# Moving the rotary products of an attention layer onto VectorE, straight from PSUM

### What does this kernel compute?

```python
# x: 2 x 1024 x 256, 16 query heads, 4 key/value heads of 128, window of 64
h = layernorm(x) * (1 + ca) + sa
q, k, v = h @ Wq + bq, h @ Wk + bk, h @ Wv + bv
def rope(x):                       # on q and k
    xe, xo = x[..., 0::2], x[..., 1::2]
    re = xe * cos - xo * sin
    ro = xe * sin + xo * cos
    return stack([re, ro], -1).reshape(x.shape)
scores = q @ k.T / sqrt(128)       # causal, at most 64 back
x = x + ga * (softmax(scores) @ v @ Wo + bo)
h = layernorm(x) * (1 + cb) + sb
x = x + gb * moe(h)                # 8 experts, top 2, 256 -> 512 -> 256
```

### What does the change do?

VectorE makes the sine product from the other half of the PSUM bank, in two instructions of 64 partitions each, ahead of the cosine product. ScalarE's two copies and GpSimd's sine product are removed, and GpSimd adds for every query and key. The signs of the sine table change places, since the table is now read at the partitions of the source.

```diff
--- before.py
+++ after.py
@@ -80,14 +80,6 @@
 IN_AROT = [e for e in ORDER if e[0] in ("q", "k", "ln")]
 
 
-def rotated_by_pool(k, e):
-
-
-    return k < 0 or e[0] == "k" or all(other[0] != "k" for other in RING[k])
-
-
-ON_POOL = [e for k in sorted(RING) for e in RING[k] if e in ROPED and rotated_by_pool(k, e)]
-ON_VECTOR = [e for e in ROPED if e not in ON_POOL]
 NZ, NA = 3, 4
 
 
@@ -378,7 +367,7 @@
 
         def rotated(e):
 
-            return (s_rotated_pool, ON_POOL.index(e) + 1) if e in ON_POOL else (s_rotated, ON_VECTOR.index(e) + 1)
+            return s_rotated, ROPED_AT[e] + 1
 
         def split_done(n):
 
@@ -631,10 +618,7 @@
                     pe.wait_ge(s_small_in, SMALL_IN)
                     pe.wait_ge(s_pool_ready, POOL_READY)
                 if k % 4 == 0:
-                    pool_sums, vector_sums = all_rotated(max(("q", k + 3, 0), ("k", h, g), key=NTH.get))
-                    pe.wait_ge(s_rotated_pool, pool_sums)
-                    if vector_sums:
-                        pe.wait_ge(s_rotated, vector_sums)
+                    pe.wait_ge(s_rotated, all_rotated(max(("q", k + 3, 0), ("k", h, g), key=NTH.get)))
                 bank = score[k % 2]
                 mm(bank[:, :], ident_b[:, :], masks[:, 1 if t == 0 else 0, :], start=True, stop=False)
                 for blk in range(2):
@@ -823,19 +807,6 @@
                 if n in POOL_X:
                     act.wait_ge(s_expert_hi, n + 1)
                     A(xst(n), xst(n), ACT.Copy, scale=W_SCALE).then_inc(s_expert_scaled, 1)
-
-            def swap(e):
-
-                r, n = ROPED_AT[e], NTH[e]
-                act.wait_ge(s_ring_filled, n + 1)
-                if r >= NZ:
-                    before, value = rotated(ROPED[r - NZ])
-                    act.wait_ge(before, value)
-                col = bias_of(e)
-                z = zrot[:, r % NZ, :]
-                bank = ring[n % 2]
-                A(z[0:64], bank[64:P, :], ACT.Identity, bias=bias_c[64:P, col:col + 1])
-                A(z[64:P], bank[0:64, :], ACT.Identity, bias=bias_c[0:64, col:col + 1]).then_inc(s_swapped, 1)
 
             for k in slot_list():
                 if 0 <= k - 2 < UNITS:
@@ -861,9 +832,6 @@
                         last = A(exps[:, k % 2, j, :], score[k % 2][:, j * P:(j + 1) * P], ACT.Exp,
                                  bias=neg_max[:, k % 2, j:j + 1], accum_out=row_sum[:, k % 2, j:j + 1])
                     last.then_inc(s_exped, 1)
-                for e in RING.get(k, ()):
-                    if e[0] in "qk":
-                        swap(e)
                 if 0 <= k < UNITS:
                     act.wait_ge(s_summed, k + 1)
                     if k >= 2:
@@ -1081,7 +1049,15 @@
                 if kind in "kq":
                     col = bias_of(e)
                     half = (i if kind == "k" else i // PER_HALF) % 2
-                    dve.wait_ge(s_swapped, ROPED_AT[e] + 1)
+                    dve.wait_ge(s_ring_filled, n + 1)
+                    r = ROPED_AT[e]
+                    z = zrot[:, r % NZ, :]
+                    if r >= NZ:
+                        before, value = rotated(ROPED[r - NZ])
+                        dve.wait_ge(before, value)
+                    for to, at in ((slice(0, 64), slice(64, P)), (slice(64, P), slice(0, 64))):
+                        S_(z[to], bank[at, :], bias_c[at, col:col + 1], sin_s[at, half * 512:(half + 1) * 512],
+                           ALU.add, ALU.mult)
                     last = S_(product(e), bank[:, :], bias_c[:, col:col + 1],
                               cos_s[:, half * 512:(half + 1) * 512], ALU.add, ALU.mult)
                 elif kind == "v":
@@ -1108,14 +1084,6 @@
                         last = V.tensor_tensor(used_rows[:, :], bank[:, HALF * NX:(HALF + 1) * NX],
                                                used_rows[:, :], ALU.add)
                 last.then_inc(s_ring_freed, 1)
-
-            def rotate(e):
-                dve.wait_ge(s_turned, ROPED_AT[e] + 1)
-                dve.wait_ge(s_ring_freed, NTH[e] + 1)
-                before, value = free_for_sum(e)
-                dve.wait_ge(before, value)
-                to, a, z = sum_of(e)
-                V.tensor_tensor(to, a, z, ALU.add).then_inc(s_rotated, 1)
 
             def low(e):
                 dve.wait_ge(s_split_hi, SPLIT_AT[e] + 1)
@@ -1210,9 +1178,6 @@
                 if 0 <= k < UNITS:
                     dve.wait_ge(s_exped, k + 1)
                     V.reciprocal(inv_sum[:, k % 2, :], row_sum[:, k % 2, :]).then_inc(s_summed, 1)
-                for e in RING.get(k - 1, ()):
-                    if e in ON_VECTOR:
-                        rotate(e)
                 for e in RING.get(k - 2, ()):
                     if e in SPLIT_AT:
                         low(e)
@@ -1359,13 +1324,12 @@
 
             for k in slot_list():
                 for e in RING.get(k - 1, ()):
-                    if e in ON_POOL:
-                        pool.wait_ge(s_turned, ROPED_AT[e] + 1)
+                    if e in ROPED_AT:
                         pool.wait_ge(s_ring_freed, NTH[e] + 1)
                         before, value = free_for_sum(e)
                         pool.wait_ge(before, value)
                         to, a, z = sum_of(e)
-                        Q.tensor_tensor(to, a, z, ALU.add).then_inc(s_rotated_pool, 1)
+                        Q.tensor_tensor(to, a, z, ALU.add).then_inc(s_rotated, 1)
                 if 0 <= k < UNITS:
                     pool.wait_ge(s_summed, k + 1)
                     if k >= 2:
@@ -1373,14 +1337,6 @@
                     Q.tensor_tensor(probs[:, k % 2, ACT_HEADS:], exps[:, k % 2, ACT_HEADS:],
                                     inv_sum[:, k % 2, ACT_HEADS:].unsqueeze(2).to_broadcast([P, 4 - ACT_HEADS, P]),
                                     ALU.mult).then_inc(s_normalized, 1)
-                for e in RING.get(k, ()):
-                    if e in ROPED_AT:
-                        r = ROPED_AT[e]
-                        half = (e[1] if e[0] == "k" else e[1] // PER_HALF) % 2
-                        z = zrot[:, r % NZ, :]
-                        pool.wait_ge(s_swapped, r + 1)
-                        Q.tensor_tensor(z, z, sin_s[:, half * 512:(half + 1) * 512], ALU.mult
-                                        ).then_inc(s_turned, 1)
                 if k == -5:
                     pool.wait_ge(s_wq_lo, 2 * EC)
                     Q.memset(valx[:, 0, :], 0.0).then_inc(s_pool_ready, 1)
@@ -1456,7 +1412,7 @@
     tokens = (np.arange(ALL)[None, None, :] * P + p[:, None, None] + np.arange(TOPK)[None, :, None] * TOKENS)
     wide = lambda v: np.ascontiguousarray(np.broadcast_to(np.asarray(v, f32), (P, len(v))))
     return dict(
-        cos_t=np.vstack([cos, cos]), sin_t=np.vstack([-sin, sin]), mask_t=masks,
+        cos_t=np.vstack([cos, cos]), sin_t=np.vstack([sin, -sin]), mask_t=masks,
         ident=np.eye(P, dtype=f32), ident16=np.eye(P, dtype=np.float16), identb=bf16_bits(np.eye(P)),
         lower=np.triu(np.ones((P, P)), 1).astype(np.float16), tokens=tokens.astype(np.int32),
         bases=wide(np.arange(NX) * REGION), reverse=wide(NX - np.arange(NX)), slot_nos=wide(np.arange(SLOTS)))
```

More of the change, by code:

```diff
@@ L300, in layer_kernel @@
         s_ring_freed = sem("ring_freed")
-        s_swapped = sem("swapped")
-        s_turned = sem("turned")
         s_rotated = sem("rotated")
-        s_rotated_pool = sem("rotated_pool")
         s_split_hi = sem("split_hi")
@@ L392, in all_rotated @@
         def all_rotated(e):
-            upto = [o for o in ROPED if NTH[o] <= NTH[e]]
-            return sum(o in ON_POOL for o in upto), sum(o in ON_VECTOR for o in upto)
+            return sum(NTH[o] <= NTH[e] for o in ROPED)
         def arot_free(e):
@@ L479, in load_expert @@
                 elif n == 4:
-                    sp.wait_ge(s_rotated, len(ON_VECTOR))
-                    sp.wait_ge(s_rotated_pool, len(ON_POOL))
+                    sp.wait_ge(s_rotated, len(ROPED))
                 elif n == 6:
```

### What does the profiler show before the change?

How to read it: one execution, slowest core, us unless ns; L and a number is a source line. 1 busy time by engine, 2 the same in 40 slices (tenths; PEclk the granted TensorE clock), 3 DMA queues, 4 the chain that set the end, 5 groups by cost and what they waited for, 6 DMA issues and landing times.

```text
span 721.7 us, 12756 instructions
## 1 busy us (share of the span) xinstructions
PE 589.9 (82%) x3828; PEld 419.3 (58%) x3861; DVE 433.6 (60%) x801; ACT 434.9 (60%) x1127; POOL 359.7 (50%) x336
## 2 busy tenths in 40 slices
PE   3948899999999999999998975204999999999900
PEld 2415677787776766777776863202666666666600
DVE  5675657666767788657767479883333333333345
ACT  2647778998797987888896877530223323233231
POOL 1286667876576687577895415751122212222223
PEclk9979999999999999999999999556999999999965
DMA  8730020000100010200010626522111111111173
GB/s 324 241 81 0 1 59 1 2 1 1 37 16 2 1 45 16 59 1 1 16 46 1 217 104 226 188 96 81 42 49 50 51 58 46 57 55 47 37 221 128
DMA packets 34417, 48.87 MB, mean 68 GB/s; under 512 B 5181, under 2 KB 26047, under 8 KB 33728
## 3 DMA queue, kind: packets, MB, share of 16 engines
q1 hardware_dynamic: 30960, 39.85, 17.9%
q0 software_dynamic: 3408, 8.41, 3.3%
HBM read 32.63 MB, written 12.60 MB: 63 GB/s over the span
## 4 chain that ended last, share of the span: by engine, by line
PE 64%; DVE 16%; issue 5%; ACT 5%; POOL 3%; DMA 3%; SPq 2%; POOLq 0%; ACTq 0%; DVEq 0%
PE y L692 8%; PE score L651 6%; PE o_ps L674 6%; PE ring L536 4%; PE ring L537 4%; PE ring L538 4%; ACT exps L861 3%; PE score L536 3%; PE t_ps L662 3%; PE o_ps L536 2%; PE t_ps L745 2%; PE score L537 2%; PE score L538 2%; PE o_ps L537 2%; PE o_ps L538 2%
## 5 line engine op out<-in xcount | busy, mean ns | idle before, releaser
L861 ACT ACTIVATE exps<-score,neg_max 128x128 f32<-128x128 f32 x256 | 90.6, 366 | 65.4 <-DVE neg_max L1184 65.1
L1382 POOL TENSOR_TENSOR zrot<-zrot,sin_s 128x512 f32<-128x512 f32 x80 | 104.9, 1314 | 40.4 <-ACT zrot L838 39.4
L1421 POOL DMA_INDIRECT results<-q_s,hT x39 | 38.4, 985 | 160.0 <-ACT q_s L922 160.0
L692 PE MATMUL y<-region,att 128*128 128x256 f16 x768 | 95.4, 275 | 1.8 <-DVE att L1203 1.8
L1373 POOL TENSOR_TENSOR probs<-exps,inv_sum 128x256 f32<-128x256 f32 x64 | 51.4, 804 | 80.0 <-DVE inv_sum L1212 80.0
L692 PEld LDWEIGHTS y<-region,att 128*128 128x128 f16 x768 | 75.7, 99 | 19.1 <-DVE att L1203 2.0
L916 ACT ACTIVATE q_s<-t_ps 128x512 f16<-128x512 f32 x39 | 23.3, 597 | 102.5 <-PE t_ps L745 102.4
L674 PE MATMUL o_ps<-pT,region 128*128 128x256 f32 x256 | 68.0, 389 | 13.7 <-DVE att L1203 13.4
L1085 DVE SCALAR_TENSOR_TENSOR arot<-ring,bias_c,region 128x512 f32<-128x512 f32 x80 | 59.3, 746 | 31.4 <-ACT zrot L838 31.0
L536 PE MATMUL ring<-hT,region 128*128 128x512 f16 x160 | 61.8, 386 | 16.8 <-DVE arot L1085 11.1
L1368 POOL TENSOR_TENSOR q_s<-arot,zrot 128x512 f32<-128x512 f32 x49 | 62.7, 1281 | 25.0 <-issue 8.1
(11 more groups left out here) (193 smaller groups left out, 1343.2 us busy)
## 6 DMA issues: line engine op xcount, KB each, us to landing
hT<-routed SPq DMA_DIRECT2D x39, 128.5 KB, 2.0
region<-results SPq DMA_DIRECT2D x16, 256.0 KB, 5.8
region<-region SPq DMA_DIRECT2D x6, 512.0 KB, 5.5
stage<-in_w SPq DMA_DIRECT2D x6, 512.0 KB, 3.9
hT<-in_w SPq DMA_DIRECT2D x6, 512.0 KB, 4.8
arot<-in_w SPq DMA_DIRECT2D x6, 512.0 KB, 3.5
q_s<-in_w SPq DMA_DIRECT2D x6, 512.0 KB, 4.1
x_s<-in_x SPq DMA_DIRECT2D x4, 512.0 KB, 6.9
```

Source lines behind the costliest of these rows:

```text
L692: last = mm(cols, att[:, k % 2, sa, n, :], wo_s[:, sw, g * HG + n, :], start=(g == 0 and n == 0 and i == 0 and u % 2 == 0), stop=(g == 3 a ...
L861: last = A(exps[:, k % 2, j, :], score[k % 2][:, j * P:(j + 1) * P], ACT.Exp, bias=neg_max[:, k % 2, j:j + 1], accum_out=row_sum[:, k % 2, ...
L1382: Q.tensor_tensor(z, z, sin_s[:, half * 512:(half + 1) * 512], ALU.mult).then_inc(s_turned, 1)
```

### How long did it take before?

| | before |
|---|---|
| median of 3 runs (lowest to highest) | 725.4 us (725.31 to 727.37) |
| the profiled execution, its span | 723.53 us, 721.7 us |
| granted TensorE clock, mean of the span | 0.936 |
| busy: TensorE | 589.9 us (82%) |
| busy: VectorE | 433.6 us (60%) |
| busy: ScalarE | 434.9 us (60%) |
| busy: GpSimd | 359.7 us (50%) |
| crossing copies, ScalarE (L837, L838) | 80 and 80, mean 685 and 682 ns |
| sine product, GpSimd (L1382) | 80, mean 1314 ns |
| sum of a query, GpSimd (L1368) | 49, mean 1281 ns |
| sum of a query, VectorE (L1118) | 15, mean 710 ns |

### What did the forecast say?

VectorE was to become the bound in the attention, with 203.2 us of work in 200 us. The sum was 725.4 + 11 (attention) + 5 (other entries), about 741 us, with a range of 731 to 756 us.

### Faster or slower?

The edit cost 4.6% of the run time.

The changed kernel took 759.5 us (median, 758.17 to 761.26) against 725.55 us for the kernel before. The ratio is 1.0464, with a 95% interval of 1.0436 to 1.0492. The forecast direction was right. The time lies above the stated range of 731 to 756 us, and the increase of 34 us is twice the 16 us that were forecast.

The account below looks back on a forecast made before the run.

Parts of the forecast that it names:

- The forecast direction: Whole kernel: slower by over 0.3%, with a chance of 0.88; 0.06 for within 0.3% and 0.06 for faster.
- ScalarE and GpSimd were said to be off the limit: Attention, 160 to 360 us: neither engine was the limit, being busy for 166.7 and 140.6 us of 200 us.
- The price of a product, 0.745 us for 64 partitions by 512 columns: VectorE's added instructions: each priced like the cosine product on the same bank, so 1.49 us per query or key.
- The sum of VectorE's work, 203 us in the 200 us: Attention, 160 to 360 us: 147.6 + 61.1 for 41 entries - 5.5 for 8 sums moved = 203.2 us.
- gets to 95 or 97% busy: Attention, 160 to 360 us: VectorE becomes the bound with some waiting left, so 200 us become about 211.
- idle time that the sine products would fill: Attention, 160 to 360 us: products fill the 12.1 us waiting for copies and much of 26.6 us waiting for exponentials.
- The queries and keys outside the steady stretch, 39 of the 80: Prologue and stretches with more room: 39 entries cost perhaps 4 or 5 us more, mostly through crowded slots.
- The way to the other side, 721 us: Attention: added work fits VectorE's idle time and TensorE's 5.2 us of gaps close; about 721 us; faster had chance 0.06.

### Why the direction was right and the size was half

**The main cause.** VectorE's two added products, about 1.5 us per query or key, made its cycle longer than TensorE's, above all in the slots in which TensorE fills both a query and a key into the ring. There VectorE's cycle became 6.98 us at the least, where TensorE needs 6.31 us, and more where normalization or the choice of experts shares the slot (8.1 us on average over the 15 such slots). With every sine product left out the kernel took 701.5 us instead of 759.5 us; with those of the 16 keys alone left out it took 737.6 us, so the keys account for 22 of the 34 us lost. All products together cost 58 us: 22 us for the keys, 1.4 us each, and 36 us for the 64 queries, 0.6 us each. The 24 us gained by taking work off the other engines bring that down to the 34 us measured.

**ScalarE and GpSimd were said to be off the limit, so that relieving them brings nothing.** ScalarE lost 106.8 us of busy time and GpSimd 87.4 us, and the kernel became slower. VectorE's 31.0 us of waiting for the crossing copies did go. And it was worth something: with the copies gone, all sums on GpSimd and no sine product on any engine, the kernel took 701.5 us, 24 us less than before. The added work used up that gain and more. Moving the sums alone to GpSimd gave 5.5 us of it (721.9 against 727.4 us); how the rest splits between the copies and GpSimd's lighter load was not tried.

**The price of a product, 0.745 us for 64 partitions by 512 columns.** This was right: 160 of them took 750 ns each, and the cosine product on 128 partitions took 751 ns. Half the partitions save no time. The Trainium skill, page VectorE: DVE Perf Modes, section Why `tensor_reduce` can't reduce along partition axis, says that the engine streams along the free dimension and that each partition is a lane of its own. By that rule the time goes with the 512 columns, and the trace agrees.

**The sum of VectorE's work, 203 us in the 200 us.** This was too high. The added products are 120.0 us in the whole kernel and the 15 sums taken away were 10.6 us, yet VectorE's busy time rose by 86.8 us only. Many of its instructions between SBUF tiles became shorter as GpSimd did less. Over units 18 to 50 VectorE's work rose from 144.1 to 184.6 us, by 40.4 us, where the forecast's prices give 54 us for the same 40 queries and keys. The kernel before, then the changed one (mean ns after the busy time):

```profile
L1122 DVE TENSOR_TENSOR hT<-arot,hT 128x512 f16<-128x512 f32 x8 | 9.5, 1192 | 0.0
L1070 DVE SCALAR_TENSOR_TENSOR xn<-xn,rstd,gates 128x256 f32<-128x256 f32 x16 | 11.6, 783 | 0.0
```

```profile
L1090 DVE TENSOR_TENSOR hT<-arot,hT 128x512 f16<-128x512 f32 x8 | 5.2, 666 | 0.0
L1038 DVE SCALAR_TENSOR_TENSOR xn<-xn,rstd,gates 128x256 f32<-128x256 f32 x16 | 8.7, 602 | 0.0
```

**The step that failed: VectorE "gets to 95 or 97% busy", so that 200 us become 211.** It got to 184.55 of 218.04 us, 85%, over units 18 to 50, the steady part of the attention. By the forecast's own way of reckoning, 184.55 us of work at 96% would have needed 192 us, less than the 195.4 us of before, and the change would have cost nothing there. It cost 22.6 us. That the forecast had a loss in this stretch at all was owed to its sum of work, which was too high. Two things were wrong in the step.

The first is the wait of 0.9 us ahead of the reciprocal, in which VectorE waits for ScalarE's exponentials. I took most of it for idle time that the sine products would fill, on the ground that they stand between the row maximum and the reciprocal in slots that are not crowded. Those slots, where neither the last nor the present one fills two banks, are few: they take 4 of the 40 queries and keys between units 18 and 50. In all others the products come ahead of the maximum, so that the wait (25.7 us before, 25.6 us after) stays in series with them. It is part of VectorE's cycle: work and this wait together fill 210.2 of the 218.0 us, 96%. It was not free to fill either: with the key's products put behind the maximum the wait went in those slots, TensorE stood for the key's bank instead, and the kernel took 778.0 us.

The second is the average. I set 203 us of work against 200 us and spread the excess evenly. A slot takes about the longer of two cycles, and slots with slack lend little to slots without. The 15 slots with a key took 24.3 of the 36.5 us that the attention lost, while the last 13 slots lost 1.9 us. With half of every sine product left out the kernel took 719.1 us, about 30% of the way from 701.5 to 759.5 us, which a cost in proportion to the work does not give.

**The queries and keys outside the steady stretch, 39 of the 80, "cost perhaps 4 or 5 us more".** This term was too small as well. The first 18 slots alone lost 12.0 us; they hold 7 of the 15 slots with a key.

**The way to the other side, 721 us, with the added work fitting into idle time.** It did not come about: what idle time stayed was in other slots, or in series with the work. The sums on GpSimd, the part of the change that costs VectorE nothing, did help when they were moved alone: 721.9 us against 727.4 us.

What is left open is how the 0.9 us of the wait and the 3 us of products share the loss, and what holding a bank for 2.25 us costs by itself. TensorE's waits for a bank grew from 3.1 to 20.0 us over the same slots, but leaving products out shortens VectorE's work and the hold at once. Freeing the bank early was only tried with ScalarE's copies back, and then the kernel took 782.7 us.

### What carries over to other kernels?

Before work is moved onto an engine that is 75% busy, add up its cycle in each kind of slot, with the waits that stay in series, and compare it with the slot's length; the average over the stretch hides both. Find out where in the engine's program the new work will stand relative to the result that the next engine waits for, and what its place does to the release of a shared buffer. Here an instruction on half the partitions cost as much as one on all (750 against 751 ns), so that two halves doubled the price.

### What did the runs show of the hardware?

Several of VectorE's instructions with both inputs in SBUF were much shorter on average when GpSimd had less to do: 1192 against 666 ns for the same 128x512 subtraction, 783 against 602 ns for a 128x256 multiply and add. Instructions that read PSUM did not move (746 and 751 ns, 742 and 741 ns). The Trainium skill, page SBUF — State Buffer, section Who interferes with whom, says that a VectorE instruction with two SBUF inputs contends with a GpSimd instruction that reads SBUF, and one with at most one SBUF input, outside the two-port modes, does not. The trace agrees, by those four pairs. ScalarE's copies, which went in the same change, are not the reason: with them back and GpSimd's work as in the changed kernel, the multiply and add took 604 ns, and with them there and GpSimd's load a little higher, 784 ns. In the run that made VectorE's half-width sine products from SBUF, the 122 products that ran beside no GpSimd instruction took at most 690 ns. All 22 that took longer, up to 1660 ns, ran beside one. The subtraction is a mean over 8 instructions only and moves with such chances: it was 806 ns in that run and 887 ns in the one without sine products.

In the run with the key's products behind the maximum TensorE's granted clock fell after a wait. It was 0.59 of full speed from 148 to 152 us, close to the lower of its two levels (1.2 and 2.4 GHz), where TensorE had stood for 2.46 us just before, and a matmul of 128x512 took 0.63 instead of 0.38 us there. From 220 to 280 us the clock was 0.89 in that run. So part of its loss is likely the clock; how much was not measured. In the kernel before and in the changed one it was 0.99 over the attention, and the clock does not explain the main result.
